# One layer of linear attention and two MLPs: numerators by matmuls of 128 rows, and another address for the turned x2

### Which function is being tuned?

```python
def reference(src, ...):                      # float32 throughout, src is (16, 512, 256)
    h = layer_norm(src, g1, be1)              # the whole block's input x is src
    q, k, v = split(h @ qkv_w + qkv_b)        # 16 heads of 16
    qf, kf = elu(q) + 1, elu(k) + 1
    kv  = einsum('bhnd,bhne->bhde', kf, v)    # the state product, 16x16 for each head
    num = einsum('bhnd,bhde->bhne', qf, kv)   # the numerators
    den = maximum(einsum('bhnd,bhd->bhn', qf, kf.sum(axis=tokens)), 1e-6)
    x = src + (num / den) @ out_w + out_b
    x = x + gelu(layer_norm(x, g2, be2) @ w1 + b1) @ w2 + b2
    x2 = layer_norm(src + x)
    f = relu(x2 @ Wq1.T + fb1) @ Wq2.T + fb2  # Wq: weights rounded to -1, 0, 1
    return layer_norm(x2 + f)
```

### What was edited?

The numerators and denominators of a chunk of 128 features come from one matmul of 128 rows and 136 columns (128 numerator columns, 8 heads' denominators), in place of two of 64 rows and 68 columns. `kvz`, its mask and its bias part are therefore 128 columns wide and hold zeros outside the 16x16 blocks of the heads. The state product stays in quarters. The results of the two tiles lie in two banks of PSUM, where those of the two halves lay. The buffers from `ones` on lie elsewhere, and in the MLP phase the gap before `x2T` grows from 64 to 448 bytes, so that both parts of `x2T` start at a multiple of 512 bytes. The masks in `const` are built at the new width.

```diff
+KW = P + HC                                   # was HW = HB + HC // R, with R = 2, HB = 64
-            mask = sb(ph, "mask", [P, HW])
+            mask = sb(ph, "mask", [P, KW])
-            bv_mask = sb(ph, "bv_mask", [P, C, HB])
+            bv_mask = sb(ph, "bv_mask", [P, C, P])
-            kvm = sb(ph, "kvm", [P, C, HB])
-            kvz = sb(ph, "kvz", [P, C, HW])
-            den = sb(ph, "den", [P, 2, R, 2 * C, HC // R])
-            rden = sb(ph, "rden", [P, 2, R, 2 * C, HC // R])
-            gap(ph, "gap_yT", 160)
+            kvm = sb(ph, "kvm", [P, C, P])
+            kvz = sb(ph, "kvz", [P, C, KW])
+            den = sb(ph, "den", [P, 2, 2 * C, HC])
+            rden = sb(ph, "rden", [P, 2, 2 * C, HC])
...
-            gap(ph, "gap_x2T", 64)
+            gap(ph, "gap_x2T", 448)
             x2T = [sb(ph, f"x2T_{k}", [P, C, N], F32R) for k in "hl"]
... kv_state
-                st = pS[:, 0:C * HW].rearrange("p (c n) -> p c n", c=C)
+                st = pS[:, 0:C * VB].rearrange("p (c n) -> p c n", c=C)
                 nc.vector.tensor_tensor(kvm[:].rearrange("p c (k n) -> p c k n", n=GB),
                                         st[:, :, 0:GB].rearrange("p c (k n) -> p c k n", k=1)
-                                        .broadcast_to([P, C, G // R, GB]),
-                                        mask[:, 0:HB].rearrange("p (o k n) -> p o k n", o=1, n=GB)
-                                        .broadcast_to([P, C, G // R, GB]), ALU.mult).then_inc(kvm_done, 1)
+                                        .broadcast_to([P, C, G, GB]),
+                                        mask[:, 0:P].rearrange("p (o k n) -> p o k n", o=1, n=GB)
+                                        .broadcast_to([P, C, G, GB]), ALU.mult).then_inc(kvm_done, 1)
                 for c in range(C):
-                    nc.vector.tensor_scalar(kvz[:, c, HB:HW], mask[:, HB:HW], st[:, c, GB:GB + 1], None,
+                    nc.vector.tensor_scalar(kvz[:, c, P:KW], mask[:, P:KW], st[:, c, GB:GB + 1], None,
                                             ALU.mult).then_inc(kvz_done, 1)
                 for c in range(C):
                     nc.vector.scalar_tensor_tensor(
-                        out=kvz[:, c, 0:HB], in0=bv_mask[:, c], scalar=st[:, c, GB:GB + 1], in1=kvm[:, c],
+                        out=kvz[:, c, 0:P], in0=bv_mask[:, c], scalar=st[:, c, GB:GB + 1], in1=kvm[:, c],
                         op0=ALU.mult, op1=ALU.add).then_inc(kvz_done, 1)
... numerators, denominators, divide
-                return (pQ[:] if h == 0 else pT[:])[:, :, 0:2 * C * HW].rearrange("p r (q n) -> p r q n", n=HW)
+                return (pQ[:] if h == 0 else pT[:]).rearrange("p t (c n) -> p (t c) n", c=C)
-                nc.vector.tensor_scalar(den[:, h], num[:, :, :, HB:HW], ATTN_EPS, None, ALU.max).then_inc(den_done, 1)
+                nc.vector.tensor_scalar(den[:, h], num[:, :, P:KW], ATTN_EPS, None, ALU.max).then_inc(den_done, 1)
-                    y_sb[:, 2 * h:2 * h + 2].rearrange("p t (c r h e) -> p r (t c) h e", c=C, r=R, h=HC // R),
-                    num[:, :, :, 0:HB].rearrange("p r q (h e) -> p r q h e", e=HD),
-                    rden[:, h].rearrange("p r q (h o) -> p r q h o", o=1).broadcast_to([P, R, 2 * C, HC // R, HD]),
+                    y_sb[:, 2 * h:2 * h + 2].rearrange("p t (c h e) -> p (t c) h e", c=C, h=HC),
+                    num[:, :, 0:P].rearrange("p a (h e) -> p a h e", h=HC),
+                    rden[:, h].rearrange("p a (h o) -> p a h o", o=1).broadcast_to([P, 2 * C, HC, HD]),
... attention_step of the tensor engine
-                            mm = nc.tensor.matmul(pS[g * GB:(g + 1) * GB, c * HW:c * HW + VB],
+                            mm = nc.tensor.matmul(pS[g * GB:(g + 1) * GB, c * VB:(c + 1) * VB],
...
                     for c in range(C):
-                        for r in range(R):
-                            q = t % 2 * C + c
-                            mm = nc.tensor.matmul((pQ if t < 2 else pT)[:, r, q * HW:(q + 1) * HW],
-                                                  qf[r * HB:(r + 1) * HB, c, t * P:(t + 1) * P],
-                                                  kvz[r * HB:(r + 1) * HB, c], start=True, stop=True)
+                        mm = nc.tensor.matmul((pQ if t < 2 else pT)[:, t % 2, c * D:c * D + KW],
+                                              qf[:, c, t * P:(t + 1) * P], kvz[:, c], start=True, stop=True)
```

More of the change, by code:

```diff
@@ L31 @@
 RING = 4
-R = 2
-HB = P // R
 G = 4
@@ L36 @@
 VB = GB + 2
-HW = HB + HC // R
+KW = P + HC
 LN_EPS = 1e-5
@@ L322, in _ @@
             sp.dma_start(row_out[:], rows_in[:, ROW_OUT:ROW_OUT + D].broadcast_to([P, D])).then_inc(s_rows_out, 16)
-            sp.dma_start(mask[:], const_in[:, P:P + HW]).then_inc(s_mask, 16)
+            sp.dma_start(mask[:], const_in[:, P:P + KW]).then_inc(s_mask, 16)
             sp.dma_start(out_raw[:], out_w.rearrange("(c p) n -> p c n", p=P)).then_inc(s_wout, 16)
@@ L1018, in v_bias @@
                 dve.wait_ge(brow_done, 2)
-                for r in range(R):
[L1020 to L1024, removed]
+                nc.vector.tensor_tensor(bv_mask[:], row_v[:].rearrange("p (c n) -> p c n", c=C),
+                                        mask[:, 0:P].rearrange("p (o n) -> p o n", o=1).broadcast_to([P, C, P]),
+                                        ALU.mult).then_inc(brow_done, 1)
+                dve.wait_ge(brow_done, 3)
             attention_step(0, more_biases, v_bias)
@@ L1548 @@
     head = np.arange(P) // HD
-    part = head % (HC // R)
-    const = np.concatenate([np.eye(P), part[:, None] == part[None, 0:HB],
-                            part[:, None] == np.arange(HC // R)[None, :]], axis=1).astype(np.float32)
+    const = np.concatenate([np.eye(P), head[:, None] == head[None, :], head[:, None] == np.arange(HC)[None, :]],
+                           axis=1).astype(np.float32)
     arrays = {
```

### What does the profiler show before the change?

One profiled execution on the slowest core, in us unless ns is written; L12 is line 12 of the kernel. 1 busy time (PEld: TensorE's weight loads), 2 busy tenths in 40 slices (PEclk: granted clock), 3 DMA queues, 4 the chain that ended last, 5 costly groups with the idle time before them and its releaser, 6 DMA issues.

```text
span 869.7 us, 17434 instructions
## 1 busy us (share of the span) xinstructions
PE 851.8 (98%) x6056; PEld 738.0 (85%) x6056; DVE 728.9 (84%) x1774; ACT 526.2 (61%) x933; POOL 278.4 (32%) x280
## 2 busy tenths in 40 slices
PE   6999999999999999999999999999999999999997
PEld 4887888888888888988889888898988889888896
DVE  6889999999986897887878878788887878878776
ACT  4766756576565747475574846657475574845724
POOL 1145332323241514324053240423414142240421
PEclk9999999999999999999999999999999999999999
DMA  9133343333520222324222242322323223142201
GB/s 338 37 130 139 122 155 137 136 139 116 194 74 25 74 73 73 122 68 149 77 91 101 67 160 78 100 96 72 134 79 124 96 72 121 48 169 72 72 26 49
DMA packets 45692, 91.56 MB, mean 105 GB/s; under 512 B 5072, under 2 KB 29392, under 8 KB 45648
## 3 DMA queue, kind: packets, MB, share of 16 engines
q1 hardware_dynamic: 45232, 90.17, 30.0%
q10 hardware_dynamic: 416, 0.80, 0.3%
HBM read 52.67 MB, written 38.27 MB: 105 GB/s over the span
## 4 chain that ended last, share of the span: by engine, by line
PE 83%; DVE 10%; DMA 3%; ACT 2%; issue 1%; SPq 0%; POOLq 0%; POOL 0%; ACTq 0%; DVEq 0%
PE pH L1254 30%; PE pO L1404 14%; PE pH L1425 13%; PE pO L1445 13%; PE pO L1409 7%; PE pH L1322 2%; PE pT L1322 1%; DMA w_raw<-xhat_blocks 1%; PE pO L1254 1%; DVE qf L803 1%; DVE kf L796 1%; PE pT L1244 1%; DVE bn L761 1%; DMA xhat_blocks<-w_raw 1%; DVE yT_l L775 1%
## 5 line engine op out<-in xcount | busy, mean ns | idle before, releaser
L305 POOL TENSOR_TENSOR rstd<-veps,half 128x4 f32<-128x4 f32 x62 | 74.0, 1194 | 415.1 <-DVE veps L298 413.3
L1041 DVE TENSOR_TENSOR hT_l<-pH,hT_h 128x512 fp32r<-128x512 f32 x128 | 87.0, 689 | 53.2 <-ACT hT_h L674 53.2
L1404 PE MATMUL pO<-w_hl,hT_h 128*128 128x512 f32 x512 | 131.2, 393 | 0.0
L669 ACT ACTIVATE pH<-pH,b1c 128x512 f32<-128x512 f32 x128 | 84.7, 662 | 53.5 <-PE pH L1254 46.2
L1404 PEld LDWEIGHTS pO<-w_hl,hT_h 128*128 128x128 f32 x512 | 92.1, 189 | 16.7
L719 ACT ACTIVATE u_sb<-pH,cols 128x512 f32<-128x512 f32 x128 | 87.3, 688 | 26.8 <-PE pH L1425 23.6
L1167 DVE TENSOR_TENSOR uT_l<-u_sb,uT_h 128x512 fp32r<-128x512 f32 x128 | 88.7, 693 | 5.8 <-ACT uT_h L723 1.4
L686 ACT ACTIVATE x1T_h<-x 128x512 fp32r<-128x512 f32 x28 | 16.1, 624 | 111.6 <-DMA x<-x_blocks 111.6
L1425 PE MATMUL pH<-x2T_h,fq 128*128 128x512 f32 x256 | 80.1, 395 | 0.0
L1425 PE MATMUL pH<-x2T_l,fq 128*128 128x512 f32 x256 | 80.1, 395 | 0.0
L1254 PE MATMUL pH<-x1T_h,w_h 128*128 128x512 f32 x256 | 79.4, 391 | 0.0
(11 more groups left out here) (167 smaller groups left out, 1824.9 us busy)
## 6 DMA issues: line engine op xcount, KB each, us to landing
x_blocks<-blocks SPq DMA_DIRECT2D x28, 512.0 KB, 2.7
src_sb<-src_dram SPq DMA_DIRECT2D x16, 512.0 KB, 3.3
x_dram<-x_sb SPq DMA_DIRECT2D x16, 512.0 KB, 2.6
x_in<-x_dram SPq DMA_DIRECT2D x16, 512.0 KB, 3.7
r_sb<-src_dram SPq DMA_DIRECT2D x16, 512.0 KB, 3.2
out_dram<-o_sb SPq DMA_DIRECT2D x15, 512.0 KB, 3.4
x<-x_blocks SPq DMA_DIRECT2D x56, 128.0 KB, 2.9
x_turned<-x_blocks SPq DMA_DIRECT2D x56, 128.0 KB, 2.9
```

The lines of the kernel that those rows point to most:

```text
L305: nc.gpsimd.tensor_tensor(rstd[n][:], veps[n][:], half4[:], ALU.pow).then_inc(scale_done[n], 1)
L669: nc.scalar.activation(pH[:, m % 4], pH[:, m % 4], ACT.Gelu, bias=b1c[:, m:m + 1]).then_inc(g_done, 1)
L1041: nc.vector.tensor_tensor(hT[1][:, m], pH[:, m % 4], hT[0][:, m].bitcast(F32), ALU.subtract).then_inc(hl_done, 1)
L1404: return nc.tensor.matmul(pO[:, t % 2], hT[0][:, m, t * P:(t + 1) * P], w2_hl[:, m], start=m == 0, stop=m == M - 1)
```

### How long did it take before?

| | us |
|---|---|
| median of 3 runs (871.91 to 873.68) | 873.23 |
| the profiled execution, its own time | 871.53 |
| its span in the trace | 869.7 |
| TensorE matmuls busy (98% of the span) | 851.8 |
| VectorE busy (84%) | 728.9 |
| ScalarE busy (61%) | 526.2 |
| share of TensorE in the chain that ended last | 83% |
| share of VectorE in that chain | 10% |

### What was expected?

The prediction took attention steps as bound by VectorE and TensorE alternating on the chain, MLP steps by TensorE's matmul pace. It summed 873.2 + 4.0 - 2.8 - 0.3 = 874.1 us, between 870.3 and 877.3.

### Did it help?

The edit hardly moved the run time (-0.21%).

| | before | after |
|---|---|---|
| median of 17 runs each, us | 873.23 (871.63 to 874.98) | 871.32 (870.44 to 872.41) |
| ratio after to before | | 0.9979, 95% interval 0.9972 to 0.9985 |
| the profiled execution, its own time | 871.53 | 872.26 |
| its span in the trace | 869.7 | 870.4 |

The changed kernel is 1.9 us faster, clear of the noise. Their spans can't be subtracted. What can be compared are stretches that repeat from step to step.

The account below looks back on a forecast made before the run.

Parts of the forecast that it names:

- The address: MLP steps: x2T moved to a multiple of 512 bytes saves 5.5 ns on each of 512 matmuls, 2.8 us.
- VectorE's wider state: Attention steps: 256 more elements ahead of kvz cost 0.27 us on the chain; 4.0 us taken over 16 steps.
- The numerators on TensorE: Attention steps: 16 instructions of 136 columns replace 32 of 68, same 2,176 columns; 0 us, within 0.1 us a step.
- The attention buffers' addresses: Attention phase: xT's move to a multiple of 512 bytes wins 0.3 us at most.
- The way to a faster kernel that was named: Numerators paced by instructions and weight loads: 0.24 us a step, 3.8 us in all, 870.3 us; faster by over 0.2%: 0.27.

### Why was the prediction wrong?

**The cause of the result.** The kernel became 1.9 us faster because its x2T operand no longer starts 128 bytes behind a multiple of 512. x2T is the moving operand of 32 matmuls in each of 16 MLP steps, where TensorE works without a gap. With that address alone changed the kernel before took 869.65 us against 873.6, and a block of those 32 matmuls 7.25 us in place of 7.45. The other half of the change, numerators by matmuls of 128 rows, gives a part of it back: alone it took 873.96 us, 1.0009 times the kernel before (1.0000 to 1.0019).

**The address, predicted at 2.8 us won.** Right in mechanism and near in size. From the profile before, 32 matmuls on x2T started 232.8 ns apart and 48 of the same shape on x1T 227.3 ns; at a multiple of 512 they start 226.6 ns apart. By the traces the 16 blocks together are 3.0 us shorter. The medians give 2.6 us (873.96 to 871.32, with the new numerators) and 4.0 us (873.6 to 869.65, with the old). A multiple of 512 isn't needed: with x2T 256 bytes behind one a block took 7.26 us.

**VectorE's wider state, predicted at 4.0 us lost.** This is the step that failed: "Over 16 steps that is 4.3 us; the first and the last steps may hide a little, so I take 4.0 us." With VectorE's instructions alone at the new width the kernel took 876.05 us, 2.4 us more by the medians (1.5 to 3.8 by the interval), and 2.80 us more between the first and the last numerators of two traces. Two things were mis-sized. A quiet step, one in which VectorE and TensorE take turns with no other wait, grew by 0.24 us and not 0.27: the two sums and the masked state became longer as their elements say (281 to 348 ns each and 283 to 415 ns), but the two instructions for the denominators' columns became shorter (240 to 227 ns each). With VectorE back at the old width in the changed kernel, half of the state left at zero, a quiet step took 15.05 us in place of 15.26. More important, not all 16 steps pay. The stretch from the first numerators to the third did not grow at all (33.00 and 32.78 us), and a step in which the turned copy of xhat came late by DMA took 16.34 us against 16.35. The rows of one quiet step were multiplied by the number of steps, without looking at which of the steps are quiet; the late copy was in the trace before.

**The numerators on TensorE, predicted at no change.** 16 matmul instructions of 136 columns take 1.87 us where 32 of 68 columns took 1.93 (the 2.00 us of the prediction came from the chain; by the timeline the next product started after 1.93). That is small, within the 0.1 us that was allowed, but it is 0.06 us a step. Between the first and the third numerators, where VectorE's width cost nothing, the kernel with the 128-row matmuls is another 0.44 us faster (32.34 against 32.78), which no row explains. With VectorE at the new width and the buffers at their old remainders in both, the 128-row matmuls bring 876.05 down to 875.04 us; the intervals of the two overlap, so this 1.0 us isn't clear of noise. By the Trainium skill, page "TensorE: Matmul & The Clock Gate", section "Why this matters for your kernels", matmuls with few rows that lie in distinct row groups run concurrently. The halves here lay in distinct row groups and alternated, in float32, and the trace shows no such gain: 60 ns for each instruction of 64 rows and 68 columns, 117 ns for one of 128 rows and 136 columns, so two halves took about as long as one whole. Whether the columns or the instructions and their weight loads set the pace of the halves, no run here separates.

**The attention buffers' addresses, predicted at 0.3 us at most.** With the buffers of the attention phase put back to their old remainders by 512, the kernel with the new numerators alone took 875.04 us against 873.96. By the two traces this isn't won in the attention phase: the last numerators start at 263.26 and 263.27 us, and the quiet steps are both 15.28 us. The difference lies in the first MLP step, where one instruction of VectorE took 2.22 us in place of 1.04. xT's move from 256 bytes behind a multiple of 512 to a multiple changed nothing (2.92 us for q in both); yT's move made the output projection 0.08 us shorter, and the wait for kvz took it back.

**The sum.** Forecast: +4.0 - 2.8 - 0.3 = +0.9 us. By medians, going from the kernel before to the changed one a part at a time: +2.4 (VectorE) - 1.0 (TensorE) - 1.1 (the old remainders given up, which the traces place in the first MLP step) - 2.6 (x2T) = -2.3 us. These terms add up by construction to 871.32 - 873.64, so they don't confirm each other; the direct comparison, beside its own runs of the kernel before, gives -1.9. The signs of the two big terms were right. Their difference was small against the error of one of them, so the sign of the sum wasn't.

**The way to a faster kernel that was named** was numerators paced by instructions, 0.24 us a step and 870.3 us. The time, 871.32 us, came near it, but by luck and not by that way: each of the 16 instructions took 0.117 us where 0.11 was assumed and the 32 together took 1.93 us and not 2.00, so TensorE won 0.06 us a step.

### What carries over to other kernels?

- When one group of matmuls runs a few ns slower than another of the same shape with no wait, compare the start addresses of their moving operands. Such a difference is small, but on an engine that is busy without a gap it is paid in full, while a saving or cost on an alternating chain is paid only in the steps where that engine really ends the wait.
- Before a cost of one step is multiplied by the number of steps, list the lengths of all steps: those that a DMA or the start decides don't pay it. And when a change has two halves of opposite sign, try each alone; here the address by itself was worth 4.0 us, the whole 1.9.
- Where a kernel's runs spread over some 3 us, compare repeated stretches of two traces and not their spans, and find the stretch in which two traces part before a difference of medians is given a cause.

### What did the runs show of the hardware?

- A 512-column matmul in float32r with its moving operand 128 bytes behind a multiple of 512 starts every 232.8 ns; at the multiple, or 256 bytes behind it, every 226.6 to 226.9 ns. Other remainders weren't tried for it.
- The 24 matmuls of 256 columns with yT stationary took 2.62 us from the first pair to the last, and 2.70 us with yT's start 128 bytes lower by 512 (192 bytes behind a multiple in place of 320). The other buffers of the phase moved with it.
- In float32, halving the rows and the columns of a matmul halves its time per instruction (60 against 117 ns), so two halves cost about as much as one whole: 1.93 and 1.87 us for the same product.
- A VectorE instruction with a scalar from PSUM was no shorter at 4 elements in a partition (240 ns) than at 8 (227 ns).
- The same VectorE instruction, 512 elements in a partition, took 1.04 us in one trace and 2.22 us in another at the same place of the program; TensorE paid 1.1 us of it.
